# A chain of gathered weights on one core: V products as packed f32 tiles, four output banks, three bursts of small products a turn, and a shorter set-up

## Chip, core and metric

One core of one Trainium2 chip. The metric is the device time of one execution in microseconds; the kernel before has a median of 200.06 us over 3 runs (199.13 to 200.7).

## What is computed

64 sequences of 64 tokens with 512 features each pass through four residual layers. Each sequence picks its own small matrices by an index.

```
x = x + x·W_baseᵀ + scale0[e]·(((x·Wtᵀ)·A0[e]ᵀ)·B0[e]ᵀ)·Wpᵀ      # e of 4, rank 16
x = x + x·W1ᵀ    + scale1[f]·(x·A1[f]ᵀ)·B1[f]ᵀ                     # f of 8, rank 16
x = x + W2[g]ᵀ·x        # mixes the 64 rows of one sequence, g of 8
x = x + W3[h]ᵀ·x        # the same, h of 200
```

The last two layers act on the tokens and the first two on the features, so the kernel applies the token layers first. With p = (I+W2)(I+W3), the product of both token layers, and y = p applied to x, the output is y·G + (y·U)·V. Here G = (I+W_baseᵀ)(I+W1ᵀ) is one 512x512 matrix for all (the name is g01), and U (512x32) and V (32x512) hold the two rank-16 parts of that sequence's e and f.

## The kernel before

Two sequences make a pair of 128 rows; there are 32 pairs, in 8 turns of 4 (`QUAD`).

**Set-up.** Weights are loaded, transposed on TensorE (`flip`), and multiplied into g01 (four `g01_step`s), `v0`, `u0T`, `gu1`, `cross` and the tables: `u_tab` in SBUF holds U for each e and each (e, f), `v_table` in DRAM holds V's rows. Products with float32r operands keep precision by splitting each factor into a high part (written by ScalarE) and a low part (the rest, written by VectorE): three products stand for one. `wpT`, `a0T`, `b0_by`, `wt`, `v1_parts` and `v0g1_parts` are such split tiles. Every bank of PSUM serves several steps in turn (`ORDER`); `ACT_STEPS` and `DVE_STEPS` list the order of the copies on ScalarE and VectorE, and a wait names a step of these lists.

**A turn** has two halves of two pairs (`half` on each engine). On TensorE a half is a burst of small f32 products, and then the wide products of its two pairs:

- z: `z_ps` = y·U for two pairs, 16 products on column tiles of 128x32, in two partial sums (`ZR`).
- y: `mix`, 32 products on 64x64 tiles, makes y of two pairs for the next half.
- tokens (half 0 only): `token_mix`, 8 products of 64x64, makes p of the next turn's pairs in `p_ps`.
- `apply` for each pair: 12 float32r products of 512 columns (y high and low by g01 high and low), and then 2 with `z` (high and low) by `v_sel`. It ends in one of two output banks, `o_ps`, and has to wait until ScalarE has copied that bank out (`copy_out`).

ScalarE and VectorE copy y out of PSUM (`copy_y`), split it (`high_y`, `low_y`), and turn z into a high and a low part by a chain of five operations (`z_half`, `z_sum`, `z` high twice, `z` low twice). VectorE builds the operands of the token products (`add_w3`, `place_w2`: eight copies of 64x64). GpSimd copies U of two pairs into `u_sel` (`place_u`: eight copies for two pairs) and gathers W3 with one indirect DMA for each pair (`gather_w3`). SyncE loads x and fetches V: sixteen DMAs of 16 rows a turn into `v_sel` (`fetch_v`), which ScalarE then doubles (`double_v`); it stores the output by halves.

TensorE's order in a half and the fetch of V read:

```python
# in half(i, h) of TensorE
z products of (i, h)          # L888..
mix(part)                     # y of the next half
token_mix(i + 1)              # only h == 0
apply(i, 2 * h); apply(i, 2 * h + 1)
```

L733 is the line of every TensorE product (`mm`), L745, L770 and L782 are transposes; L619 is `copy_y`, L444 `high_y`, L626 `low_y`, L667 `place_w2`, L465 `copy_out`, L340 `place_u`, L330 `gather_w3`, L274 `fetch_v`.

Of the kernel before, what the change touches and what calls it, by code (L numbers as in the profile page):

```python
# [5 lines left out]
ALU = mybir.AluOpType  # L6
ACT = mybir.ActivationFunctionType
F32 = mybir.dt.float32
# [16 lines left out]
QUADS = PAIRS // QUAD  # L25
R0 = E0 * RANK
R1 = E1 * RANK
EF = E0 * E1
ZR = 4 * RANK

# [7 lines left out]
def build(nc, x, e0_ids, e1_ids, e2_ids, e3_ids, w_base, w_t, a0, b0, w_p, s0, w1, a1, b1, s1, w2, w3, out):  # L38
# [9 lines left out]
    with ctx:  # L48
# [3 lines left out]
        def sem(name):  # L52
# [3 lines left out]
        v_table = nc.dram_tensor("v_table", [R0 + R1, 2 * D], F32, kind="Internal").ap()  # L56
# [10 lines left out]
        ef_code = sb("ef_code", [1, PAIRS], I32)  # L67
        g_code = sb("g_code", [1, QUADS], I32)
        lane = sb("lane", [PART, PAIRS], I32)
        lane64 = sb("lane64", [PART, PAIRS], I32)  # L70
        w3_rows = sb("w3_rows", [PART, PAIRS], I32)

# [14 lines left out]
        v_sel = [sb(f"v_sel{u}", [PART, 2, D], F32R) for u in range(QUAD)]  # L87

        third = ExitStack()
        wpT = sb("wpT", [PART, 2, KC, D], F32R, of=third)  # L90
        third.close()
        o_sb = sb("o_sb", [PART, QUAD, D])
        yy = [sb(f"yy{u}", [PART, KC, 2, PART], F32R) for u in range(QUAD)]

        wt = sb("wt", [PART, 2, KC, D], F32R)
# [8 lines left out]
        w2_sb = sb("w2_sb", [PART, E2 // 2, SEQ])  # L104
        b0_by = sb("b0_by", [PART, 2, KC, E0, RANK], F32R)
        b0_now = sb("b0_now", [PART, KC, E0, RANK])
        b1_by = sb("b1_by", [PART, KC, E1, RANK])
        a0T = sb("a0T", [PART, 2, KC, R0], F32R)
# [7 lines left out]
        v1_parts = sb("v1_parts", [PART, 2, D], F32R)  # L116
        cross_all = sb("cross_all", [PART, E1, E0, RANK])
        cross = sb("cross", [PART, 2, EF * RANK], F32R)
        v0g1_parts = sb("v0g1_parts", [R0, 2, D], F32R)
# [10 lines left out]
        z = sb("z", [PART, 2, PART], F32R)  # L130
        z_half = sb("z_half", [ZR, 2, SEQ])
        z_sum = sb("z_sum", [ZR, 2, SEQ])
        y_all = [sb(f"y_all{n}", [PART, KC, PART]) for n in range(2)]

        y_ps = ctx.enter_context(nc.psum_tensor("y_ps", [PART, 2, D], F32))
        o_ps = [ctx.enter_context(nc.psum_tensor(f"o_ps{n}", [PART, D], F32)) for n in range(2)]
        z_ps = ctx.enter_context(nc.psum_tensor("z_ps", [PART, D], F32))
        p_ps = ctx.enter_context(nc.psum_tensor("p_ps", [PART, D], F32))
        spare_ps = [ctx.enter_context(nc.psum_tensor(f"spare_ps{n}", [PART, D], F32)) for n in range(2)]

        bank = [y_ps[:, 0, :], p_ps[:, :], y_ps[:, 1, :], spare_ps[0][:, :],
                o_ps[0][:, :], o_ps[1][:, :], z_ps[:, :], spare_ps[1][:, :]]
# [5 lines left out]
        zero_set = sem("zero_set")  # L148
# [6 lines left out]
        wt_split = sem("wt_split")  # L155
        b0_in, b1_in, w2_in = sem("b0_in"), sem("b1_in"), sem("w2_in")
        w3_in = [sem(f"w3_in{n}") for n in range(3)]
        w1_plus, wb_plus = sem("w1_plus"), sem("wb_plus")
# [6 lines left out]
        iota_set, code_step, code_set, rows_set = sem("iota_set"), sem("code_step"), sem("code_set"), sem("rows_set")  # L165
        w2_placed = sem("w2_placed")
# [3 lines left out]
        z_halved, z_summed = sem("z_halved"), sem("z_summed")  # L170
        yf_set = sem("yf_set")
        u_placed = sem("u_placed")
        z_done, zh_set, zl_set = sem("z_done"), sem("zh_set"), sem("zl_set")
        v_in = [sem(f"v_in{u}") for u in range(QUAD)]
        v_twice = sem("v_twice")
        o_done, o_set = sem("o_done"), sem("o_set")
# [8 lines left out]
        ORDER = {"g1_0": 0, "g1_1": 1, "g1_2": 2, "g1_3": 3, "wpT_0": 0, "wpT_1": 1, "wpT_2": 2, "wpT_3": 3,  # L185
# [3 lines left out]

        ACT_STEPS = ["g1_0", "wb_high_0", "g1_1", "wb_high_1", "g1_2", "g1_3", "b0_high", "wb_high_2", "wb_high_3",  # L190
                     "wpT_0", "wpT_1", "wpT_2", "wpT_3", "a1T", "a0T", "wt_high", "v0", "v0T", "v1", "v1_high",
                     "gu1T", "cross_high", "v0g1", "u0T", "gu1", "u0",
                     "g01_0", "g01_1", "g01_2", "g01_3"]
        DVE_STEPS = ["g1_0", "wb_low_0", "g1_1", "wb_low_1", "g1_2", "g1_3", "b0_low", "wb_low_2", "wb_low_3",
                     "wpT_0", "wpT_1", "wpT_2", "wpT_3", "a1T", "w2T_0", "w2T", "a0T",
                     "v0T", "v1_low", "cross", "cross_low", "v0g1", "u0T",
# [10 lines left out]
        def z_of(rows):  # L207

            return z_ps[rows, 0:2 * SEQ].rearrange("p (n t) -> p n t", n=2)

        def next_half(i, h):

            return i + (h + 1) // 2, (h + 1) % 2
# [7 lines left out]
        def _(sp):  # L221
# [10 lines left out]
            for k in range(2):  # L232
                load_wb(k)
            for h in range(2):
                sp.dma_start(wp_sb[:, 2 * h:2 * h + 2, :], wp_rows[:, 2 * h:2 * h + 2, :]).then_inc(wp_in[h], 16)
            sp.dma_start(b0_sb[:, :, :, :], b0.rearrange("e (p s) r -> p e s r", s=KC)).then_inc(b0_in, 16)
            for k in range(2, KC):
                load_wb(k)
            sp.dma_start(ids[:, 3, :], e3_ids.partition_broadcast(PART)).then_inc(e3_in, 16)
            sp.dma_start(a1_sb[:, :], a1.rearrange("f r d -> (f r) d")).then_inc(a1_in, 16)  # L240
            sp.dma_start(wt_sb[:, :, :], w_t.rearrange("(c p) d -> p c d", p=PART)).then_inc(wt_in, 16)
            sp.dma_start(w2_sb[:, :, :], w2.rearrange("(n g) c d -> (g c) n d", g=2)).then_inc(w2_in, 16)
            sp.dma_start(a0_sb[:, :], a0.rearrange("e r d -> (e r) d")).then_inc(a0_in, 16)
            sp.dma_start(b1_sb[:, :, :, :], b1.rearrange("e (p s) r -> p e s r", s=KC)).then_inc(b1_in, 16)

# [6 lines left out]
            def store_last(u):  # L252
                sp.wait_ge(o_set, QUAD * (QUADS - 1) + u + 1)
                sp.dma_start(out_rows[:, PAIRS - QUAD + u, :], o_sb[:, u, :]).then_inc(o_out[u // 2], 16)

            def store(i, h):

                sp.wait_ge(o_set, QUAD * i + 2 * h + 2)
                sp.dma_start(out_rows[:, bass.ds(QUAD * i + 2 * h, 2), :],
                             o_sb[:, 2 * h:2 * h + 2, :]).then_inc(o_out[h], 16)  # L260
# [4 lines left out]
            def fetch_v(i, u):  # L265

                wait(sp, o_done, QUAD * (i - 1) + u + 1)
                code = sp.value_load(ef_code[0:1, bass.ds(QUAD * i + u, 1)], min_val=0, max_val=(E0 * E1) ** 2 - 1)
                for b in range(2):
                    e = (code >> (5 * b)) & (E0 - 1)  # L270
                    f = (code >> (5 * b + 2)) & (E1 - 1)
                    for part, row in ((0, e * RANK), (1, f * RANK + R0)):
                        to = 32 * b + 16 * part
                        sp.dma_start(v_sel[u][to:to + RANK, :, :].rearrange("p h d -> p (h d)").bitcast(F32),  # L274
                                     v_table[bass.ds(row, RANK), :]).then_inc(v_in[u], 16)

            sp.wait_ge(setup_dve, DVE_DONE["v1_low"])
            sp.dma_start(v_table[R0:, :],
                         v1_parts[:, :, :].rearrange("p h d -> p (h d)").bitcast(F32)).then_inc(table_out, 16)
            sp.wait_ge(setup_dve, DVE_DONE["v0g1"])  # L280
            sp.dma_start(v_table[0:R0, :],
                         v0g1_parts[:, :, :].rearrange("p h d -> p (h d)").bitcast(F32)).then_inc(table_out, 16)
            sp.wait_ge(table_out, 32)
            sp.wait_ge(zero_set, 1 + QUAD)
            sp.wait_ge(code_set, 1)
            for u in range(QUAD):
                fetch_v(0, u)

            def half(i, h, loads=True):
                if loads:  # L290
                    load(i + 1 + h, 1 - h)
                for u in range(2 * h, 2 * h + 2):
                    fetch_v(i + 1, u)
                store(i, h)

            load(1, 0)
            for h in range(2):
                half(0, h)
            with sp.Fori(1, QUADS - 2) as i:
                for h in range(2):  # L300
                    half(i, h)
            for h in range(2):
                half(QUADS - 2, h, h == 0)

# [6 lines left out]
        def _(pool):  # L311
# [14 lines left out]
            def gather_w3(pairs):  # L326


                for j in pairs:
                    pool.indirect_dma_start(  # L330
                        out=w3_all[:, j, :], out_offset=None, in_=w3_flat,
                        in_offset=bass.IndirectOffsetOnAxis(ap=w3_rows[:, j:j + 1], axis=0)
                    ).then_inc(w3_in[min(j // QUAD, 2)], 16)

            def place_u(i, u):

                code = pool.value_load(ef_code[0:1, bass.ds(QUAD * i + u, 1)], min_val=0, max_val=(E0 * E1) ** 2 - 1)
                for b in range(2):
                    for part, e in ((0, (code >> (5 * b)) & (E0 - 1)), (1, ((code >> (5 * b)) & (EF - 1)) + E0)):
                        nc.gpsimd.tensor_copy(  # L340
                            u_sel[u % 2][:, :, b, RANK * part:RANK * part + RANK],
# [631 lines left out]
```

## Time and profile before

| | us |
|---|---|
| median of 3 runs | 200.06 |
| the profiled execution | 200.39 |
| its span, first to last instruction | 198.6 |
| TensorE busy in the span | 179.5 |
| VectorE / ScalarE / GpSimd busy | 97.4 / 94.3 / 71.6 |

The profile is of one execution. Times in a row are in microseconds from the start of the span, unless they are marked ns. PE is TensorE's products, PEld its weight loads, DVE VectorE, ACT ScalarE, POOL GpSimd, SP SyncE. A row of the timeline merges instructions of one kind that follow each other (x12). An f32 product that is no transpose leaves two records. The profile names tiles without their numbers: `o_ps`, `spare_ps`, `z_ps`, `p_ps` and `y_ps` are banks of PSUM, and in the set-up a row can carry the name of a bank that is lent to another step.

### The profile page before, as it was taken

The page shows a single profiled execution, that of the slowest core. Times are in us where ns is not written, and L with a number is a line of the kernel's source. Part 1 is how long each engine was busy: PE and PEld are TensorE (multiplying, and loading weights), DVE is VectorE, ACT ScalarE, POOL GpSimd, SP SyncE. Part 2 cuts the span into 40 slices and gives each one's busy share as a digit, 9 for nine tenths or more (in the row PEclk, how much of TensorE's full clock was granted, in tenths as well). Part 3 has the DMA queues.
Part 4 walks back from the last instruction along what each step waited for, and adds up shares of the span by engine and source line. Part 5 has one row for each costly group of instructions (what it writes and reads, how often), then busy time and mean ns, then how long its engine had stood idle before and what let it go on. Part 6 is the DMA issues. An engine that isn't in the chain of part 4 may idle for free.

```text
span 198.6 us, 7261 instructions
## 1 busy us (share of the span) xinstructions
PE 179.5 (90%) x2304; PEld 141.7 (71%) x2304; DVE 97.4 (49%) x232; ACT 94.3 (48%) x183; POOL 71.6 (36%) x184
## 2 busy tenths in 40 slices
PE   6799899499778969999989989998999999999992
PEld 6478476277657858787777868786787778887781
DVE  1184867855681735275255607452752556154210
ACT  2363662205625736364555546463654555564521
POOL 2625398202362117413730643174046303113000
PEclk9969999999999999999999999999999999999999
DMA  4999403032264656264737463655647382752412
GB/s 72 393 363 295 154 3 125 15 73 84 71 220 127 179 170 240 83 213 132 250 92 253 119 233 119 217 175 169 213 136 231 108 262 90 252 169 90 173 73 88
DMA packets 19081, 32.39 MB, mean 163 GB/s; under 512 B 5878, under 2 KB 5878, under 8 KB 19062
## 3 DMA queue, kind: packets, MB, share of 16 engines
q1 hardware_dynamic: 17744, 31.11, 48.7%
q0 software_dynamic: 1024, 1.05, 2.0%
q8 instruction: 8, 0.13, 0.3%
q14 instruction: 11, 0.09, 0.2%
q10 hardware_dynamic: 294, 0.01, 0.1%
HBM read 22.98 MB, written 9.18 MB: 162 GB/s over the span
## 4 chain that ended last, share of the span: by engine, by line
PE 59%; issue 11%; ACT 10%; DVE 10%; DVEq 5%; DMA 2%; another core or an unknown queue 1%; POOL 0%; ACTq 0%
PE o_ps L733 35%; PE y_ps L733 8%; PE z_ps L733 6%; DVE y_all L619 4%; PE p_ps L733 3%; ACT yy L444 3%; DVEq L667 3%; PE spare_ps L733 3%; DVE w_sel L667 2%; DMA w_sb<-in_L_cond_W_dram 2%; PE y_ps L745 2%; DVEq L657 2%; ACT z L477 1%; ACT v_sel L458 1%
## 5 line engine op out<-in xcount | busy, mean ns | idle before, releaser
L733 PE MATMUL o_ps<-g,yy 128*128 128x512 f32 x384 | 95.1, 396 | 0.0
L733 PEld LDWEIGHTS o_ps<-g,yy 128*128 128x128 f32 x384 | 70.8, 188 | 16.0
L340 POOL COPY u_sel<-u_tab 128x64 f32 x128 | 28.0, 243 | 87.0 <-PE z_ps L733 67.3
L330 POOL DMA_INDIRECT w_all<-in_L_cond_weights_dram,w_rows x32 | 31.5, 984 | 12.8 <-issue 9.6
L465 ACT ACTIVATE o_sb<-o_ps 128x512 f32<-128x512 f32 x32 | 19.1, 598 | 32.3 <-PE o_ps L733 29.5
L444 ACT ACTIVATE yy<-y_all 128x512 fp32r<-128x512 f32 x32 | 19.5, 633 | 25.4 <-DVE y_all L619 21.5
L633 DVE TENSOR_TENSOR z_sum<-z_ps,z_half 64x128 f32<-64x128 f32 x16 | 4.5, 283 | 50.2 <-ACT z_half L472 50.2
L626 DVE TENSOR_TENSOR yy<-y_all,yy 128x512 fp32r<-128x512 f32 x32 | 20.8, 691 | 2.8 <-ACT yy L444 1.6
L619 DVE COPY y_all<-y_ps 128x512 f32<-128x512 f32 x32 | 20.6, 686 | 0.5
L733 PE MATMUL o_ps<-v_sel,z 128*128 128x512 f32 x64 | 20.1, 394 | 0.0
L458 ACT ACTIVATE v_sel<-v_sel 64x512 fp32r<-64x512 f32 x32 | 18.9, 625 | 1.4 <-DMA v_sel<-v_table 0.8
L733 PE MATMUL y_ps<-p_now,x_raw 64*64 64x64 f32 x1024 | 18.9, 221 | 0.3 <-issue 0.3
L667 DVE COPY w_sel<-w2T 64x64 f32 x64 | 14.7, 229 | 7.4 <-issue 2.7
L733 PEld LDWEIGHTS y_ps<-p_now,x_raw 64*64 64x64 f32 x1024 | 16.6, 134 | 2.2 <-issue 0.8
L733 PEld LDWEIGHTS z_ps<-y_all,u_sel 128*32 128x32 f32 x512 | 8.6, 109 | 13.3 <-issue 13.3
L733 PE MATMUL z_ps<-y_all,u_sel 128*32 128x64 f32 x512 | 11.6, 222 | 6.8 <-issue 3.6
L641 DVE TENSOR_TENSOR z<-z_sum,z 32x128 fp32r<-32x128 f32 x32 | 9.2, 287 | 12.4 <-ACT z L477 11.8
L733 PEld LDWEIGHTS o_ps<-v_sel,z 128*128 128x128 f32 x64 | 12.0, 188 | 2.4
L477 ACT ACTIVATE z<-z_sum 32x128 fp32r<-32x128 f32 x32 | 9.9, 309 | 7.0 <-DVE z_sum L633 6.6
L733 PE MATMUL o_ps<-g,wb 128*128 128x512 f32 x24 | 7.0, 433 | 0.0
L450 ACT ACTIVATE p_now<-p_ps 128x256 f32<-128x256 f32 x8 | 3.1, 385 | 7.4 <-PE p_ps L733 5.2
L472 ACT ACTIVATE z_half<-z_ps 64x128 f32<-64x128 f32 x16 | 4.4, 275 | 4.1 <-PE z_ps L733 3.9
(124 smaller groups left out, 142.6 us busy)
## 6 DMA issues: line engine op xcount, KB each, us to landing
x_raw<-in_x_dram SPq DMA_DIRECT2D x16, 512.0 KB
v_sel<-v_table SPq DMA_DIRECT2D x128, 64.0 KB, 2.0
out_dram<-o_sb SPq DMA_DIRECT2D x14, 512.0 KB, 3.1
w_sb<-in_L_cond_W_dram SPq DMA_DIRECT2D x4, 256.0 KB, 4.9
wb_sb<-in_L_cond_W_base_dram SPq DMA_DIRECT2D x4, 256.0 KB, 6.4
wp_sb<-in_L_cond_Wp_dram SPq DMA_DIRECT2D x2, 512.0 KB, 6.9
wt_sb<-in_L_cond_Wt_dram SPq DMA_DIRECT2D x1, 1024.0 KB, 9.5
out_dram<-o_sb SPq DMA_DIRECT2D x4, 256.0 KB, 2.3
```

The costliest lines, as they stand in the source:

```text
L330: pool.indirect_dma_start(out=w3_all[:, j, :], out_offset=None, in_=w3_flat, in_offset=bass.IndirectOffsetOnAxis(ap=w3_rows[:, j:j + 1], a ...
L340: nc.gpsimd.tensor_copy(u_sel[u % 2][:, :, b, RANK * part:RANK * part + RANK], u_tab[:, :, bass.ds(e, 1), :].rearrange("p k a r -> p k (a r)")
L444: nc.scalar.activation(yy[u][:, :, 0, :], y_all[u % 2][:, :, :], ACT.Copy).then_inc(yh_set, 1)
L458: nc.scalar.activation(v_sel[u][ZR:, 0, :], v_sel[u][0:ZR, 0, :].bitcast(F32), ACT.Copy).then_inc(v_twice, 1)
L465: nc.scalar.activation(o_sb[:, u, :], o_ps[u % 2][:, :], ACT.Copy).then_inc(o_set, 1)
L477: nc.scalar.activation(z[rows, :, toks], z_sum[rows, :, :], ACT.Copy).then_inc(zh_set, 1)
L619: nc.vector.tensor_copy(y_all[u % 2][:, :, :].rearrange("p k (b t) -> p b k t", b=2), y_of(u)).then_inc(yf_set, 1)
L626: nc.vector.tensor_tensor(yy[u][:, :, 1, :], y_all[u % 2][:, :, :], yy[u][:, :, 0, :].bitcast(F32), ALU.subtract).then_inc(yl_set, 1)
L633: nc.vector.tensor_tensor(z_sum[:, :, :], z_of(slice(0, ZR)), z_half[:, :, :], ALU.add).then_inc(z_summed, 1)
L641: nc.vector.tensor_tensor(z[ZR + ZR // 2 * b:ZR + ZR // 2 * (b + 1), :, toks], z_sum[rows, :, :], z[rows, :, toks].bitcast(F32), ALU.subtr ...
L667: nc.vector.tensor_copy(w2_sel[rows, u, :], w2T[rows, bass.ds(g, 1), :].rearrange("p a c -> p (a c)")).then_inc(w2_placed, 1)
L733: return nc.tensor.matmul(dst, lhsT, rhs, start=start, stop=stop)
```

## The change

- **V products.** z stays f32 and is one copy, `z[:, h, :]`; there are no partial sums. V's rows are f32 and not split. After the wide products of all four pairs, `close` issues eight f32 products with K = 32, 64 output rows and 512 columns, one for each sequence of the turn. `z_rows` gives each its own 32 rows of the array and the two halves of the output its own 64 columns, so that the eight are on eight different 32x64 tiles.
- **Output banks.** Four instead of two, one for each pair of the turn; all four are copied out after `close`, two by ScalarE and two by VectorE.
- **Order of a turn.** TensorE: z of pairs 0 and 1 and tokens (right behind the close of the turn before); apply 0; y of pairs 2 and 3; apply 1; z of pairs 2 and 3 and y of the next turn's pairs 0 and 1; apply 2 and 3; close. The last turn closes between apply 2 and apply 3.
- **V fetched by gather.** GpSimd issues two indirect DMAs a turn (128 rows of 2 KB each) in place of SyncE's sixteen; `find_row_shift` and `find_v_rows` compute their row numbers on VectorE. They wait for the y products, and so do the gathers of W3, of which 17 are issued ahead (15 in the set-up) and then 3 a turn.
- **Set-up.** `wpT`, `a0T`, `b0_now` and `wt_sb` are used in f32 without splitting; v0 and u0T come from one run of f32 products on two column tiles. The high part of the first block of wb moves to VectorE, the first g01 step begins with its four high products, gu1T is computed in two parts around the transpose of v0, v0g1 moves behind gu1, the first tokens ahead of g01 step 2, and apply 0 of the first turn waits for each quarter of g01 by itself. Loads move from ScalarE's queue to SyncE's, and w2's layout changes.

```diff
-        v_table = nc.dram_tensor("v_table", [R0 + R1, 2 * D], F32, kind="Internal").ap()
+        v_table = nc.dram_tensor("v_table", [R0 + R1, D], F32, kind="Internal").ap()
...
+        def z_rows(u, b):
+            at = SEQ // 2 * (2 * (u % 2) + (b + u // 2) % 2)
+            return slice(at, at + SEQ // 2)
...
+            def fetch_v(i):
+                wait(pool, v_done, 2 * QUAD * i)
+                for h in range(2):
+                    pool.indirect_dma_start(
+                        out=v_sel[:, h, :], out_offset=None, in_=v_table,
+                        in_offset=bass.IndirectOffsetOnAxis(ap=v_rows[:, h, i:i + 1], axis=0)
+                    ).then_inc(v_in, 16)
...
-            gather_w3(range(0, QUAD))
-            pool.wait_ge(setup_act, ACT_DONE["wt_high"])
-            nc.gpsimd.tensor_tensor(wt[:, 1, :, :], wt_sb[:, :, :], wt[:, 0, :, :].bitcast(F32),
-                                    ALU.subtract).then_inc(wt_split, 1)
-            gather_w3(range(QUAD, 2 * QUAD))
-            for t in v_sel:
-                nc.gpsimd.memset(t[:, 1, :].bitcast(F32), 0.0).then_inc(zero_set, 1)
+            gather_w3(range(0, W3_FIRST - 2))
...
             for i in range(QUADS):
+                pool.wait_ge(z_done, 2 * i + 1)
+                place_u(i, 1)
+                pool.wait_ge(y_done, QUAD * i + 4)
+                fetch_v(i)
+                if i < QUADS - 1:
+                    pool.wait_ge(z_done, 2 * i + 2)
+                    place_u(i + 1, 0)
+                    first = W3_FIRST + W3_TURN * i
+                    if first < PAIRS:
+                        pool.wait_ge(y_done, QUAD * (i + 1) + 2)
+                        wait(pool, w3_more, 16 * W3_TURN * i)
+                        gather_w3(range(first, first + W3_TURN))
...
+            def turn(i, first=False):
+                if not first:
+                    for u in (0, 2):
+                        copy_out(i - 1, u)
+                copy_z(i, 0)
+                copy_p(i + 1)
+                for u in range(2, QUAD):
+                    high_y(i, u)
+                copy_z(i, 1)
+                for u in range(2):
+                    high_y(i + 1, u)
...
+            def turn(i, first=False, ahead=True, more=True):
+                if not first:
+                    for u in (1, 3):
+                        copy_out(i - 1, u)
+                pass_y(i, 1)
+                if ahead:
+                    place_w2(i + 2)
+                if more:
+                    pass_y(i + 1, 0)
+                if ahead:
+                    add_w3(i + 2)
...
+            pe.wait_ge(wt_in, 16)
             for s in range(KC):
+                mm(bank_of("u0T")[0:R0, :], b0_now[:, s, :, :].rearrange("p e r -> p (e r)"), wpT[:, s, :],
+                   s == 0, s == KC - 1)
+                last = mm(bank_of("u0T")[R0:, :], a0T[:, s, :], wt_sb[:, s, :], s == 0, s == KC - 1)
...
+            def close(last=False):
+                for u in range(QUAD):
+                    opens = last and u == QUAD - 1
+                    for b in range(2):
+                        rows, to = z_rows(u, b), slice(SEQ * b, SEQ * b + SEQ)
+                        mm(o_ps[u][to, :], z[rows, u // 2, :], v_sel[rows, u // 2, :],
+                           opens, not opens).then_inc(v_done, 1)
...
+            def turn(i, first=False, last=False):
+                reduce_ready(i, 0)
+                if not first and not last:
+                    token_ready(i + 1)
+                reduce(0)
+                if not first and not last:
+                    token_mix(i + 1)
...
+                apply(i, 0, next_ready, first)
+                mix(1)
+                if first:
+                    token_mix(1)
+                apply(i, 1)
+                reduce_ready(i, 1)
+                if not last:
+                    mix_ready(i + 1, 0)
+                reduce(1)
...
+                    mix(0)
+                    apply(i, 2)
+                    apply(i, 3, lambda: close_ready(i, 1))
+                    close()
```

## Rows read from the trace of the kernel before

**Rows 1.** The page: span, and TensorE's busy time and share.

```profile
span 198.6 us, 7261 instructions
...
PE 179.5 (90%) x2304; PEld 141.7 (71%) x2304; DVE 97.4 (49%) x232; ACT 94.3 (48%) x183; POOL 71.6 (36%) x184
```

**Rows 2.** Stretches: start:end, length, busy us (instructions) by engine, PEclk, DMA share, GB/s.

```profile
30.00:40.00 10.00, 7.22 (x37) 4.32 (x35) 7.72 (x16) 2.50 (x5) 5.22 (x8) 1.00 0.22 75
...
126.00:144.00 18.00, 17.35 (x264) 14.00 (x264) 8.62 (x24) 9.42 (x19) 7.38 (x20) 1.00 0.56 185
```

**Rows 3.** Chain that ended last (start, length, what): turns 4, 5, 6 and the end.

```profile
126.15 0.65 PE z_ps L733 x32
...
144.27 0.65 PE z_ps L733 x32
...
162.38 0.65 PE z_ps L733 x32
...
164.12 0.47 PE p_ps L733 x16
164.59 6.64 PE o_ps L733 x28
171.22 0.58 PE z_ps L733 x32
171.81 1.09 PE y_ps L733 x64
172.90 6.64 PE o_ps L733 x28
...
195.13 0.60 ACT o_sb L465
```

**Rows 4.** Timeline of turn 4: start, length, engine, line, operation, tile [idle before <-releaser].

```profile
128.29 2.59 PEld L733 LDWEIGHTS o_ps<-g,yy 128*128 128x128 f32 x12
...
131.38 2.71 PEld L733 LDWEIGHTS o_ps<-g,yy 128*128 128x128 f32 x12
...
134.25 0.94 POOL L330 DMA_INDIRECT w_all<-in_L_cond_weights_dram,w_rows  x1 [0.30 <-issue]
...
134.91 0.70 PE L733 MATMUL z_ps<-y_all,u_sel 128*32 128x64 f32 x30
...
136.12 0.30 PE L733 MATMUL z_ps<-y_all,u_sel 128*32 128x64 f32 x2 [0.50 <-issue]
136.15 0.60 ACT L465 ACTIVATE o_sb<-o_ps 128x512 f32<-128x512 f32 x1 [2.48 <-PE o_ps L733]
```

**Rows 5.** The same chain: set-up and start of turn 1.

```profile
10.37 1.65 PE z_ps L733 x3
...
17.66 0.47 PE y_ps L782 x4
...
36.58 1.97 issue
...
71.91 0.65 PE z_ps L733 x32
```

**Rows 6.** Timeline of the set-up, VectorE and GpSimd.

```profile
33.63 4.10 DVE L667 COPY w_sel<-w2T 64x64 f32 x8 [0.43 <-issue]
34.20 1.94 POOL L369 MEMSET v_sel<- 128x512 f32 x4
```

**Rows 7.** Page, costliest groups (count, busy us, mean ns), and the software DMA queue.

```profile
L340 POOL COPY u_sel<-u_tab 128x64 f32 x128 | 28.0, 243 | 87.0 <-PE z_ps L733 67.3
L330 POOL DMA_INDIRECT w_all<-in_L_cond_weights_dram,w_rows x32 | 31.5, 984 | 12.8 <-issue 9.6
...
L619 DVE COPY y_all<-y_ps 128x512 f32<-128x512 f32 x32 | 20.6, 686 | 0.5
...
L667 DVE COPY w_sel<-w2T 64x64 f32 x64 | 14.7, 229 | 7.4 <-issue 2.7
...
q0 software_dynamic: 1024, 1.05, 2.0%
```

More of the change, by code:

```diff
@@ L25 @@
 QUADS = PAIRS // QUAD
+W3_FIRST = 17
+W3_TURN = 3
 R0 = E0 * RANK
@@ L263, in _ @@
                 load(0, h)
[L265 to L275, printed above, removed]
@@ L285, in _ @@
[L285 to L294, printed above, removed]
-            load(1, 0)
-            for h in range(2):
-                half(0, h)
+            sp.wait_ge(setup_act, ACT_DONE["v1"])
+            sp.dma_start(v_table[R0:, :], v1[:, :]).then_inc(table_out, 16)
@@ L299, in _, with turn @@
+            sp.wait_ge(setup_act, ACT_DONE["v0g1"])
+            sp.dma_start(v_table[0:R0, :], v0g1[:, :]).then_inc(table_out, 16)
+            load(1, 0)
+            load(1, 1)
+            load(2, 0)
+            def turn(i, loads=2):
+                for h in range(2):
+                    store(i - 1, h)
+                    if loads > h:
+                        load(i + 1 + h, 1 - h)
             with sp.Fori(1, QUADS - 2) as i:
-                for h in range(2):
-                    half(i, h)
@@ L302, in _ @@
-            for h in range(2):
-                half(QUADS - 2, h, h == 0)
+                turn(i)
+            turn(QUADS - 2, 1)
+            turn(QUADS - 1, 0)
             for u in range(QUAD):
@@ new lines, in copy_out @@
+                nc.scalar.activation(o_sb[:, u, :], o_ps[u][:, :], ACT.Copy).then_inc(o_set, 1)
+            def turn(i, first=False):
[7 more added lines that the diff above has]
+                copy_z(i, 1)
+                for u in range(2):
+                    high_y(i + 1, u)
+            read("v0g1", v0g1[:, :], bank_of("v0g1")[0:R0, :])
@@ L500, in _ @@
-            for h in range(2):
-                half(0, h)
-            with act.Fori(1, QUADS - 1) as i:
-                for h in range(2):
-                    half(i, h)
-            for h in range(2):
-                half(QUADS - 1, h, last=True)
+                if t == 0:
+                    high_y(0, 1)
+            turn(0, first=True)
+            with act.Fori(1, QUADS - 1) as i:
+                turn(i)
+            for u in (0, 2):
+                copy_out(QUADS - 2, u)
+            copy_z(QUADS - 1, 0)
@@ L888, in half @@
-            def half(i, h, first=False, last=False):
-                to, part = next_half(i, h)
-                more = not (last and h == 1)
+                    if first:
+                        pe.wait_ge(setup_dve, DVE_DONE[f"g01_{k}"])
+                    mm(o_ps[u][:, :], yy[u][:, k, 0, :], g01[:, 0, k, :], k == 0 and not behind_v, False)
+                    mm(o_ps[u][:, :], yy[u][:, k, 0, :], g01[:, 1, k, :], False, False)
+                    if k == KC - 1 and ready is not None:
+                        ready()
```

478 lines of the change are left out of this document (231 added, 247 removed), and 6 rows, old and new, of the table ORDER.

## The prediction

> **What bounds the kernel now.** I read the page first: TensorE is busy 90% of a span of 198.6 us [rows 1], so what counts is its own work and the gaps in it. The stretches say where the gaps are: from 30 to 40 us it works 7.22 of 10, while an inner turn is filled to 17.35 of 18 [rows 2]. The chain gives the shape of a turn. Turn 6 runs without a gap: token work 0.47, z 0.65 and 0.58, y 1.09 twice, and twice 28 wide products in 6.64, from 162.38 to 179.54, which is 17.16 us [rows 3]. Turn 4 takes 144.27 − 126.15 = 18.12 us for the same work. Its timeline shows most of the 0.96 us: 30 z records run, then nothing for half a microsecond, and the last 2 begin at 136.12, when ScalarE also first sees a result that had been waiting; the last gather of the turn ended 0.9 us before [rows 4]. I call this the pause, at 0.55 us. The remaining 0.4 us is lost at the turn's start, where z waits behind the token products for VectorE's eight copies. TensorE enters turn 1 at 71.91 [rows 5], so set-up and turn 0 cost as much as four smooth turns.
>
> **Prices.** The first weight loads of two pairs stand 131.38 − 128.29 = 3.09 us apart, for 14 wide products (512 columns, f32r), so one costs 0.221. The second 14 last until z at 134.91, 3.53 us: leaving the wide products for a burst of small tiles costs 0.44 [rows 4]. Twelve wide products are thus 2.65. A small f32 product of 64 columns leaves two records. z (16 products on four column tiles) takes 0.58, y (32 on four 64x64 tiles) 1.09: 0.51/16 = 0.032 a product. Tokens (8 products on two tiles) take 0.47, 0.059 each [rows 3]. Half the tiles, half the pace: tiles work side by side, and a product holds its tile for about 0.118 to 0.128.
>
> **The turn afterwards.** Of the 56 wide products 8 go: −8 × 0.221 = −1.77. What replaces them is `close`: eight f32 products of 512 columns, each on its own 32x64 tile. At eight times the columns one holds its tile 8 × 0.118 to 8 × 0.128, 0.94 to 1.02 us. No row has 32-row tiles or eight at once. If all eight run together the close is 1.0; in two rounds 2.0; one after another 8.0. I take 1.0, because the nearest rows, tokens, y and z, all show as many tiles at work as there are. The third burst costs one more exit, 0.44, and a little for splitting z from y (0.58 − 16 × 0.032 = 0.07). A turn is then 17.16 − 1.77 + 1.0 + 0.44 + 0.07 = 16.9.
>
> Does anything else end last in it? Counted from the end of a close: ScalarE empties bank 0 in 0.6, under z and tokens (1.05), so the first pair finds it free, with 0.3 to spare for signals; the others have longer. The first pair runs until 4.1, y until 5.3, the second pair until 8.4, z and y until 10.1, two pairs until 15.8, close until 16.9. VectorE needs four passes of 0.69 [rows 7] after each y and has 5.0 and 6.8 us; the eight copies of `place_w2` (8 × 0.229) now stand between the two and are a turn early, which removes the 0.4 us at the turn's start. The z path's sums and halves (ACT z_half, DVE z_sum, four splits) become one copy whose result is due only at the close. GpSimd places eight blocks in 2 us at 243 ns each and issues five gathers at 0.98 + 0.30 [rows 7], about 11 us of 16.9. The v gathers start at 5.3, are issued by 8.0 and are due at 15.8; they have 7.8 us to land. The waits put ahead of GpSimd's gathers queue only its own later work: `place_u` for the next turn, issued from 9.2 to 12, due at 17.
>
> The pause: the gathers move with it. The last v gather ends near 8.0, so a pause ending 0.9 later falls on the z burst that starts at 8.4, half covered; the last weight gather ends near 15.5, and its pause falls into the close, whose products are long. Bounds are 0 and 2 × 0.55 a turn; I take 0.3, half of one.
>
> **Set-up and turn 0.** TensorE's present course: first g01 step at 10.37, first Wp transposes at 17.66, a wait of 1.97 at 36.58, turn 1 at 71.91 [rows 5]. Afterwards, with 0.69 a VectorE pass, 0.6 a ScalarE pass and 0.5 four transposes:
> - VectorE makes wb's first high part itself, so step 0 starts at 9.4 with four products and resumes at 10.8 after the low part of g1; two steps end at 15.2 instead of 17.66. `find_row_shift`'s ten small operations lie in VectorE's idle time before 8.6.
> - Transposes of Wp, A1, A0 and w2 end at 18.7. The merged f32 product (v0 and u0T, two column tiles, four rounds of 0.94) replaces 24 wide products (5.3): 19.0 to 22.8. `wt` has no split any more (GpSimd's pass and its wait go).
> - v1, gu1T in two halves around v0T, cross: 28.0. VectorE adds seven operations of 0.2 for `v_rows` and has cross at 28.7; splitting it ends 30.1. Under that TensorE does gu1 and v0g1 until 31.4, then u0 and the `up` products until 34.1.
> - VectorE's eight w2 copies cost 4.10 beside GpSimd's memset [rows 6] and held v0g1 and u0T behind them, hence the wait of 1.97. Memset and order go; at 2.5 with their code load they end at 33.0, and `up` passes at 35.8.
> - TensorE: tokens, g01 step 2, y, step 3: 34.2 + 0.6 + 2.65 + 1.2 + 2.65 = 41.3. GpSimd's 15 gathers (1.28 each, from 17) end at 36.2 and its first eight blocks at 38.7, in time.
> - Turn 0: VectorE's last low part of g01 comes at 44.3 (w2 copies, adds, two y copies, then six passes), so the first pair ends at 45.4; y and tokens 47.0, second pair 50.1, z and y 51.8, two pairs 57.5, close 58.5.
>
> **Sum.** 58.5, six turns of 16.9 = 101.4, the last turn 16.9 − 0.47 − 1.09 + 0.5 (close between its last pairs) = 15.8, pauses 7 × 0.3 = 2.1: 177.8. The tail of copy and store stays 198.6 − 195.13 = 3.5 [rows 3]: a span of 181.3. The profiled execution took 200.39, 1.8 more than its span: 183.1. Its time lies 0.3 above the median of 200.06: **182.7 us**. Of the 17 us, 13.4 are won before turn 1.
>
> **Rivals.** (a) The close runs in two rounds: eight turns × 1.0 more, 190.7. The Trainium skill (TensorEngine Tiling (Array Packing), Restrictions and Gotchas) says that different row tiles cannot write one PSUM bank at the same time. In this close two row tiles share each of the four banks, so by that rule only four products run at once, which is this case. Against it, the token products also sit on two row tiles with one bank: one at a time, eight of them would take 8 × 0.118 = 0.94, and they take 0.47. (b) The close runs one product after another, 8.0 instead of 1.0: 8 × 7 = 56 more, 239. It ends above the time before as soon as a close costs 1.0 + 17.4/8 = 3.2. For it speaks only that in-order issue of long products, two records each, shows in no row; against it z and y. (c) The v gathers land late. Software descriptors moved 1.05 MB in 2.0% of 16 engines' span [rows 7], 64 engine-us, 16.5 MB per engine-ms; half a megabyte a turn needs 2 us on sixteen engines, 32 on one. Beyond 7.8 every microsecond adds to each turn; on four engines, 8 us, nothing is lost yet. On one, 24 us a turn. Against it, nothing now waits for a gather in an inner turn, though these have a whole turn to land. (d) The gain of the set-up is smaller: the two halves of the merged product do not overlap (+3.8), the early steps run at the pace of the 1.65 us for three products at 10.37 (+2), VectorE's row is longer: about 188.
>
> **Chances.** Forecast 0.68; (a) 0.11; (b) 0.03; (c) 0.03; (d) 0.15. The forecast's own range, from no pause to two a turn (−2.1, +5.6) and 2 us of set-up either way, is 178.6 to 190.3; where the third burst's exit is hidden (−0.44 a turn, 3.5 in all) it reaches down to 176 with part of these. The range 176 to 191 takes in (a) and (d) and leaves out (b), (c) and mixes of several cases. A measurement of this kernel can tell about 1% from no change. Faster by over 1%: 0.93; within 1%: 0.02; slower: 0.05.
>
> **What would show it.** First z burst of turn 0 near 41 and turn 1 entered near 58.5; inner turns of 16.9 to 17.2 from z to z; the records of the close beginning within 0.1 us of each other and ending 1.0 us later; no idle time before the first pair of a turn; v_sel landed before 15.8 in its turn. A close of 2 us, z or close waiting for v_sel, or TensorE waiting for VectorE before `up` or g01 for longer than given would make it wrong.

## The result, and the profile after

The changed kernel takes 190.87 us (median of 10 runs, 189.64 to 193.26); the kernel before takes 199.94 in the runs beside it. The ratio is 0.957, interval 0.953 to 0.961: 9 us faster, where 17 were forecast. The profiled execution took 190.31 and spans 188.2.

From the page of the changed kernel: the span and TensorE's row, as in [rows 1], and the granted clock in 40 slices of 4.7 us.

```profile
span 188.2 us, 6435 instructions
PE 174.3 (93%) x2360; PEld 130.9 (70%) x2360; DVE 90.9 (48%) x213; ACT 48.6 (26%) x97; POOL 79.9 (42%) x194
PEclk9999999657999999999999999999999999999999
```

TensorE is fuller than before, but its granted clock dips in the eighth to tenth slice, 33 to 47 us: in the set-up. The chain that ended last (start, length, what), as in [rows 3, 5]; `issue` is time in which an engine waited for nothing that the profile shows:

```profile
28.24 7.26 another core or an unknown queue
...
35.60 0.70 DVE cross_all L541
...
43.74 3.55 PE o_ps L739 x12
47.29 0.85 PE y_ps L739 x46
48.14 0.33 issue
48.47 0.36 PE y_ps L739 x4
...
50.36 2.94 PE o_ps L739 x12
...
69.73 0.58 PE z_ps L739 x32
...
79.61 6.71 PE o_ps L739 x40
86.32 0.73 PE z_ps L739 x31
...
185.11 0.60 ACT o_sb L477
```

Two things are to be seen. From 69.73 on a turn has hardly a gap: the first lasts 86.32 − 69.73 = 16.59 us, and turns 1 to 5 take 16.65 in the mean, where 16.9 and a pause of 0.3 were forecast. But turn 1 begins at 69.73, not at 58.5, and the 7.26 us ahead of `cross_all` have no releaser that the profile knows (`remote` in a row of the timeline). The sum closes: turn 1 is 11.2 late, turns 1 to 7 take 115.4 instead of 119.3, the tail 3.1 instead of 3.5. That is 6.9 us above the forecast span of 181.3.

The timeline of the changed kernel (start, length, engine, line, operation; in brackets the idle time before it and what ended it), at the wait and at the first close:

```profile
28.15 0.94 POOL L316 DMA_INDIRECT w_all<-in_L_cond_weights_dram,w_rows  x1 [0.30 <-issue]
...
28.62 3.03 PE L739 MATMUL y_ps<-g,v0T 128*64 128x512 f32 x12
...
35.60 0.69 DVE L541 TENSOR_TENSOR cross_all<-z_ps,owner 128x512 f32<-128x512 f32 x1 [7.36 <-remote]
...
68.61 1.11 PE L739 MATMUL o_ps<-v_sel,z 32*64 32x512 f32 x16
```

VectorE ends its own row of `find_v_rows` at 28.24, and TensorE's `cross` products begin at 26.87 and last 1.53; so `cross_all` could begin near 28.7, as forecast. It begins at 35.60. TensorE runs on until 31.65 and then stands too. GpSimd issues one gather after another from 17.50 to 36.57. The close, on the other hand, is as forecast: its 16 records, two for each product, take 1.11 us in all; eight begin within 0.05 us of each other (68.61 to 68.66), and the other eight 0.48 later.

Stretches of the changed kernel (busy us and instructions of PE, PEld, DVE, ACT, POOL; then PEclk, DMA share, GB/s), as in [rows 2]:

```profile
31.50:35.50 4.00, 0.14 (x1) 0.00 (x0) 0.00 (x0) 0.00 (x0) 2.92 (x4) 0.90 0.08 25
...
37.70:42.00 4.30, 3.46 (x7) 2.32 (x8) 3.28 (x12) 1.34 (x3) 0.00 (x0) 0.50 0.13 30
```

In four microseconds only GpSimd works, and the DMA engines are 8% busy, so it is no lack of bandwidth. After this idle time TensorE's granted clock is 0.50, the 1.2 GHz level, and its products take longer.

### The profile page after: what moved, and what is told of

Same layout as the page of the kernel before. It is cut to its first block, busy times and chain, and to the rows that moved or that the text cites. A ratio compares the mean times of both kernels' runs of the same rounds, so it can differ in the third digit from the quotient of the medians.

```text
span 188.2 us, 6435 instructions
## 1 busy us (share of the span) xinstructions
PE 174.3 (93%) x2360; PEld 130.9 (70%) x2360; DVE 90.9 (48%) x213; ACT 48.6 (26%) x97; POOL 79.9 (42%) x194
## 4 chain that ended last, share of the span: by engine, by line
PE 77%; SPq 8%; another core or an unknown queue 4%; DMA 3%; DVE 3%; issue 2%; ACT 1%; DVEq 0%
PE o_ps L739 57%; PE y_ps L739 11%; PE z_ps L739 5%; PE p_ps L739 3%; DMA ids<-in_itok_B_dram 3%; SPq L248 2%; SPq L227 1%; SPq L230 1%; SPq L235 0%; SPq L244 0%; DVE cross L546 0%; DVE cross_all L541 0%; DVE v_rows L527 0%; DVE v0T L541 0%
## 5 line engine op out<-in xcount | busy, mean ns | idle before, releaser
L325 POOL DMA_INDIRECT v_sel<-v_table,v_rows x16 | 15.8, 987 | 20.7 <-PE y_ps L739 18.3
L676 DVE COPY o_sb<-o_ps 128x512 f32<-128x512 f32 x15 | 9.7, 687 | 21.3 <-PE o_ps L739 21.3
L668 DVE COPY w_sel<-w2T 64x64 f32 x64 | 12.9, 201 | 14.0 <-issue 7.7
L441 ACT ACTIVATE o_sb<-o_ps 128x512 f32<-128x512 f32 x16 | 8.7, 595 | 27.5 <-PE o_ps L739 27.5
L739 PE MATMUL o_ps<-g,wb 128*128 128x512 f32 x48 | 12.7, 414 | 0.5 <-ACT g L385 0.4
L739 PEld LDWEIGHTS o_ps<-g,wb 128*128 128x128 f32 x48 | 9.2, 199 | 3.2 <-ACT g L385 0.6
L739 PE MATMUL o_ps<-v_sel,z 32*64 32x512 f32 x128 | 8.9, 613 | 0.0
L435 ACT ACTIVATE z<-z_ps 128x64 f32<-128x64 f32 x16 | 3.7, 229 | 11.4 <-PE z_ps L739 11.4
L739 PE MATMUL p_ps<-w_now,w_sel 64*64 64x64 f32 x128 | 5.9, 235 | 0.0
L739 PEld LDWEIGHTS p_ps<-w_now,w_sel 64*64 64x64 f32 x128 | 4.8, 145 | 1.2 <-DVE u_tab L541 0.7
```

The costliest lines, as they stand in the source:

```text
L325: pool.indirect_dma_start(out=v_sel[:, h, :], out_offset=None, in_=v_table, in_offset=bass.IndirectOffsetOnAxis(ap=v_rows[:, h, i:i + 1], ...
L435: nc.scalar.activation(z[:, h, :], z_ps[:, 0:SEQ], ACT.Copy).then_inc(z_set, 1)
L441: nc.scalar.activation(o_sb[:, u, :], o_ps[u][:, :], ACT.Copy).then_inc(o_set, 1)
L668: nc.vector.tensor_copy(w2_sel[rows, u, :], w2T[rows, bass.ds(g, 1), :].rearrange("p a c -> p (a c)")).then_inc(w2_placed, 1)
L676: nc.vector.tensor_copy(o_sb[:, u, :], o_ps[u][:, :]).then_inc(o_set_dve, 1)
L739: return nc.tensor.matmul(dst, lhsT, rhs, start=start, stop=stop)
```

## Experiments: where the 11 us are lost

**gap8** stops GpSimd after eight gathers, until `cross` is split.

```diff
-            gather_w3(range(0, W3_FIRST - 2))
+            gather_w3(range(0, 2 * QUAD))
+            pool.wait_ge(setup_dve, DVE_DONE["cross_low"])
+            gather_w3(range(2 * QUAD, W3_FIRST - 2))
```

> GpSimd stops after 8 of the 15 gathers of the set-up and goes on when VectorE has split cross. Theory G (the unbroken run of gathers keeps VectorE from starting cross: it waits 7.36 us, from 28.24 to 35.60, although its data are there at 28.4): cross begins before 29.5, TensorE's clock doesn't fall, turn 1 is entered 8 to 11 us earlier (59 to 62), the time is 180 to 183. Rival V (VectorE's own row computation ahead of cross is what it waits for) and rival W (a real event about 35.5): cross begins at 35 again, the time stays near 191.

188.78 us, ratio 0.951 (0.943 to 0.959). Its timeline:

```profile
26.60 0.94 POOL L316 DMA_INDIRECT w_all<-in_L_cond_weights_dram,w_rows  x1 [0.30 <-issue]
...
27.65 0.60 ACT L387 ACTIVATE v0T<-y_ps 128x512 fp32r<-128x512 f32 x1 [3.25 <-PE y_ps L741]
...
30.77 0.69 DVE L543 TENSOR_TENSOR cross_all<-z_ps,owner 128x512 f32<-128x512 f32 x1 [0.32 <-PE z_ps L741]
...
43.78 0.38 ACT L430 ACTIVATE p_now<-p_ps 128x256 f32<-128x256 f32 x1 [7.41 <-remote]
```

The 7 us ahead of `cross_all` are gone, but the 180 to 183 of theory G did not come. A wait of 3.25 ends 0.11 after the eighth gather, and behind the second row of gathers (33.11 to 41.55) ScalarE starts `p_now` only at 43.78, after 7.41 us without work, though its token products ended at 38.4. The wait goes with the gathers; moving them moved it.

**vlate** puts VectorE's row numbers behind the split of `cross`.

```diff
-            find_v_rows()
             dve.wait_ge(ident2_set, 5)
...
             low(cross[:, 1, :], ...)
+            find_v_rows()
```

> find_v_rows moves behind the split of cross; the gathers stay. Rival V: cross begins at about 28.5 (when TensorE has it) and the time falls to 180 to 183. Theory G: cross still begins at 35 or later, or the same wait stands at another place of VectorE before 36; the time stays within 2 us of 190.9.

190.46 us (one run): `cross_all` begins at 38.91 after an idle time of 8.68. VectorE's added operations are not the cause.

**now3** has no gathers ahead of the loop. Zeros stand in their place, so W3 is left out for the first 17 pairs.

```diff
-            gather_w3(range(0, W3_FIRST - 2))
+            nc.gpsimd.memset(w3_all[:, 0:W3_FIRST, :], 0.0).then_inc(w3_zero, 1)
...
-            gather_w3(range(W3_FIRST - 2, W3_FIRST))
```

> Leaves out the 17 gathers of W3 ahead of the loop (one memset of zeros takes their place, so turns 0 to 4 mix with the identity alone there). Theory H (while GpSimd issues gathers, TensorE's signals reach the other engines late; the marker of the probe saw cross 8 us late, and the wait moved to other signals in the other runs): no engine waits for TensorE's finished work in the set-up, cross begins within 0.5 us of TensorE's last product of it, the z burst of turn 0 comes near 42 and turn 1 is entered at 58 to 60; the time is 179 to 182. Rival W (a signal of TensorE is late there for a reason of its own): turn 1 at 66 to 70, 188 to 191.

178.82 us (one run), a span of 176.7. Its chain:

```profile
28.84 0.70 DVE cross_all L540
...
34.39 0.68 PE p_ps L738 x16
35.07 2.99 PE o_ps L738 x12
...
58.52 0.58 PE z_ps L738 x32
```

`cross_all` at 28.84 and turn 1 at 58.52: within 0.2 us of the forecast of 28.7 and 58.5. All of the delay of turn 1 hangs on the gathers. It splits by comparing the two chains: 35.60 − 28.84 = 6.8 us of wait; from `cross_all` through the tokens and the 12 wide products behind them 11.69 us instead of 9.22, 2.5 more at the lower clock; and the y burst from 47.29 to 50.36 takes 3.07 instead of 1.09, 2.0 more, beside the last two gathers of the set-up (47.19 to 49.40).

**probe** adds one small VectorE operation ahead of `cross_all`, which waits for nothing, and one on ScalarE that waits for the same TensorE product.

```diff
             find_v_rows()
+            nc.vector.memset(mark_dve[:, :], 0.0)
...
+            act.wait_ge(setup_ps, place["cross"] + 1)
+            nc.scalar.activation(mark_act[:, :], ident[:, 0:16], ACT.Copy)
```

> Two markers, the order otherwise as it is: a small memset on VectorE without a wait right behind find_v_rows, and a small copy on ScalarE that waits for TensorE's signal of cross alone. If TensorE's signal itself is late, both VectorE and ScalarE's marker start at about 35.5 and the memset runs at 28.3. If only VectorE is held, ScalarE's marker runs at 28.5 and the memset tells whether VectorE can issue at all (28.3) or not (35.5). Time as the changed kernel, 190.9 within 1.5.

188.68 us (one run). Its timeline:

```profile
29.54 0.07 DVE L626 MEMSET mark_dve<- 128x16 f32 x1
...
38.00 0.21 ACT L417 ACTIVATE mark_act<-ident 128x16 f32<-128x16 f32 x1 [9.27 <-remote]
38.07 0.69 DVE L545 TENSOR_TENSOR cross_all<-z_ps,owner 128x512 f32<-128x512 f32 x1 [8.46 <-remote]
```

VectorE's mark runs at once and both waiting operations start together 8 us late. I first read this as TensorE's signal (the semaphore that says that its product is done) coming late. One mark was too few to carry that, as the next run shows.

**marks** gives VectorE 48 operations that wait for nothing, and ScalarE 16 that wait only for the eighth of them.

```diff
             find_v_rows()
+            for n in range(48):
+                last = nc.vector.memset(mark_dve[:, n, :], 0.0)
+                if n == 7:
+                    last.then_inc(mark_set, 1)
...
+            act.wait_ge(mark_set, 1)
+            for n in range(16):
+                nc.scalar.activation(mark_act[:, n, :], ident[:, 0:16], ACT.Copy)
```

> 48 small memsets on VectorE behind the rows of the V fetch (VectorE is free from 28.2 and cross_all begins at 35.60 in the changed kernel), the eighth of which signals ScalarE, which then runs 16 small copies; neither row waits for TensorE. Theory S (only TensorE's signals come late while GpSimd gathers): the memsets follow each other without a gap at about 0.07 us each, from 28.2 to about 32, ScalarE begins its copies within 0.1 us of the eighth memset and runs them without a gap at about 0.2 each, and cross_all still begins at 35 to 39. Theory I (the waiting engines themselves are not fed with instructions while GpSimd gathers, and the signal is in time): the memsets or the copies break off after some of them and go on only after 34. Theory A (all signals between engines come late): ScalarE's first copy begins several microseconds after the eighth memset. Time 188 to 192 by each.

190.61 us (one run). Its timeline:

```profile
28.09 0.94 POOL L319 DMA_INDIRECT w_all<-in_L_cond_weights_dram,w_rows  x1 [0.31 <-issue]
...
28.24 0.46 DVE L629 MEMSET mark_dve<- 128x16 f32 x17
28.51 1.80 ACT L419 ACTIVATE mark_act<-ident 128x16 f32<-128x16 f32 x16 [0.88 <-DVE mark_dve L629]
...
29.20 0.07 DVE L629 MEMSET mark_dve<- 128x16 f32 x1 [0.51 <-issue]
...
35.58 0.94 POOL L319 DMA_INDIRECT w_all<-in_L_cond_weights_dram,w_rows  x1 [0.30 <-issue]
...
39.16 0.53 DVE L629 MEMSET mark_dve<- 128x16 f32 x20 [0.63 <-issue]
39.70 0.69 DVE L547 TENSOR_TENSOR cross_all<-z_ps,owner 128x512 f32<-128x512 f32 x1
```

Seventeen memsets run in 0.46 us. Then ten times one or two come, after idle times of 0.51 to 1.34 us, though they wait for nothing; 2.6 us after the last gather the remaining twenty run in 0.53, and `cross_all` follows at once. For VectorE theory I holds: it is not handed its next instructions. ScalarE's sixteen copies ran without a gap (28.51 to 30.31), so this run does not show the same of ScalarE; its long waits are those of the other runs. Theory S falls, as the memsets need no signal. Theory A falls for the one signal tested: VectorE's reached ScalarE within 0.1 us of the eighth memset, beside a gather. Nor does a running gather as such hold VectorE, for the first seventeen memsets all ran during one (28.09 to 29.03).

The Trainium skill (Runtime: NRT & Kernel Launch, Instruction fetch mechanics) says that an engine's sequencer fetches the next block of instructions while it runs the current one, and that the cost of crossing from block to block is mostly hidden. In this run something was not hidden, but a slow fetch is not shown: the trace has no transfer on its instruction queues between 28 and 40 us, nor beside the broken bursts of the run ungated (below) at 93 and 111 us. Which engines these queues serve the trace does not say, so whether instructions were loaded late or decoded late stays open.

**warm** was to keep TensorE at work through the wait.

```diff
+            for _ in range(40):
+                nc.tensor.transpose(bank[1][:, 0:PART], ident[:, :], ident[:, :])
             free_bank("u0")
```

> 40 transposes of 128x128 on TensorE into a free bank, behind the products of v0g1, where TensorE stood idle from 31.6 to 36.35; they need 40 x 0.155 = 6.2 us and end near 38. Their results are not used. Theory C (the slow steps between 36 and 43 come from the granted clock of 0.50, which fell because TensorE stood still): the clock stays at 1.00 through 31.5 to 43, token products and g01 step 2 take 0.68 and 2.95 instead of 1.05 and 3.55, cross_all to the tokens takes about 5.6 instead of 7.1, and turn 1 starts about 2.4 us earlier for the same cross_all: 187 to 189.5. Theory G (the gathers slow these steps): no gain, 190 to 192.

195.16 us, ratio 0.975 (0.967 to 0.982): slower than the changed kernel, and neither theory's number. The stops fell elsewhere: ScalarE began `v0T` only 4.2 us after its products (25.4 to 29.58), and then `gu1T` was late, and VectorE's `cross_all` too (38.91, though its products end at 33.2). By the first two TensorE stood idle for 4.08 and 3.48 us ahead of the 40 transposes, and these themselves then stood on the chain for 4.37. From the chain and two stretches of this kernel:

```profile
37.77 4.77 PE y_ps L739 x12
42.54 4.37 PE p_ps L980 x40
```

```profile
37.70:42.30 4.60, 4.60 (x13) 2.46 (x12) 2.29 (x6) 1.11 (x2) 0.00 (x0) 0.53 0.00 0
42.30:47.00 4.70, 4.70 (x46) 4.62 (x43) 0.95 (x5) 0.59 (x1) 0.00 (x0) 1.00 0.12 28
```

It still answers the second question. From 37.7 to 42.3 no gather runs, the clock is 0.53 after TensorE stood still, and the twelve products of `v0g1` take 4.77 us instead of 3.03; once the clock is 1.00, the 2.4 GHz level, tokens and the wide products behind them (49.2 to 52.8) take 0.61 and 2.97. In gap8 the row of these wide products, beside gathers and at a clock of 1.00, is 3.04 long, and in the changed kernel 3.62. So the slow steps after the wait are the clock's, not the gathers'.

## Experiments: the loop

**burst2** drops the third burst in all turns but the first.

```diff
                 reduce(0)
+                if not first:
+                    mix(1)
...
-                apply(i, 0, next_ready, first)
-                mix(1)
+                apply(i, 0, next_ready if first else None, first)
                 if first:
+                    mix(1)
```

> Turns 1 to 7 put y of pairs 2 and 3 into the burst of z and tokens: two bursts a turn, as before the change. By the prediction's price of the third burst (0.44 for leaving the wide products and 0.07 for the split) a turn falls from 16.65 to 16.1 to 16.2, 3.5 us in all: 187.4. Rival: the exit costs nothing or the banks come free too late: no change, 190.9; the set-up's wait is untouched by either.

186.94 us, ratio 0.944 (0.936 to 0.953). Its chain, one turn:

```profile
85.22 0.65 PE z_ps L739 x32
...
87.43 5.66 PE o_ps L739 x24
...
94.77 6.71 PE o_ps L739 x40
```

The next turn begins at 101.57, so a turn is 16.35, against 16.65 in the mean of the changed kernel: the third burst costs 0.3, not the 0.44 + 0.07 of the forecast. The same 24 wide products take 5.66 alone and 6.71 with the close: it costs 1.05.

**ungated** drops GpSimd's waits for the y products ahead of the loop's gathers.

```diff
-                pool.wait_ge(y_done, QUAD * i + 4)
                 fetch_v(i)
...
-                        pool.wait_ge(y_done, QUAD * (i + 1) + 2)
```

> The changed kernel without GpSimd's waits for the y products ahead of the gathers of the loop. Theory H: gathers then run beside the first y burst and the signals of z and y come late; VectorE's copies have slack of 3 us, so a turn grows by 0 to 1 us: 191 to 197. Rival: the waits do nothing, 190.9.

203.34 us, ratio 1.021 (1.005 to 1.037): the whole gain is gone. Its timeline in one turn:

```profile
92.39 0.98 POOL L325 DMA_INDIRECT v_sel<-v_table,v_rows  x1 [0.43 <-issue]
...
92.86 1.13 PE L737 MATMUL y_ps<-p_now,x_raw 64*64 64x64 f32 x46
93.67 0.94 POOL L325 DMA_INDIRECT v_sel<-v_table,v_rows  x1 [0.30 <-issue]
...
94.37 0.36 PE L737 MATMUL y_ps<-p_now,x_raw 64*64 64x64 f32 x6 [0.37 <-issue]
...
95.10 0.46 PE L737 MATMUL y_ps<-p_now,x_raw 64*64 64x64 f32 x12 [0.37 <-issue]
...
95.49 3.01 PE L737 MATMUL o_ps<-g,yy 128*128 128x512 f32 x12
```

A burst of 64 records that holds no wait breaks off after 46. Six come at 94.37 and the last twelve from 95.10, 0.73 us later, and the wide products follow 0.9 us after the second gather. The burst takes 2.63 instead of 1.09, and a turn 18.1 instead of 16.6. The expectation of 191 to 197 had only late signals in it; here TensorE's own products break off, with the gathers as the only difference. The y burst of the set-up in the changed kernel breaks off the same way, into 46 and three times six, 0.76 us apart.

I read this as the stop of marks, now on TensorE. Six records in 0.73 us are 0.12 each, and a wide product needs 0.22, so at that pace the stop would not show in wide products, as the 3.04 of gap8 bears out. That is what the waits on the y products buy: the gathers run under wide products.

## Experiments: other ways to load W3

**spw3** lets SyncE load the first 17 pairs with plain DMAs, two for each pair, and **spw3_burst2** does so with the bursts of burst2.

```diff
+            for j in range(W3_FIRST):
+                for b in range(2):
+                    e = sp.value_load(ids[0:1, 3, 2 * j + b:2 * j + b + 1], ...)
+                    sp.dma_start(w3_all[SEQ * b:SEQ * b + SEQ, j, :], ...)
             sp.wait_ge(setup_act, ACT_DONE["v1"])
...
-            gather_w3(range(0, W3_FIRST - 2))
```

> The same 17 pairs of W3 are loaded by SyncE, two plain DMAs of 16 KB each with the row from a register, in place of GpSimd's gathers ahead of the loop; nothing is left out. Theory H: GpSimd's descriptor work is what holds the signals, so this is as fast as with no gathers: 179 to 183. Rival T (the transfers themselves or their completion signals hold TensorE's signals, whoever issues them): 188 to 191.

> SyncE's loads of W3 and the two-burst order together. Theory H and the price of the third burst (0.5 a turn): 176 to 179. If the two gains are the same time won twice: 180 to 183.

200.77 us, ratio 1.007 (1.001 to 1.012), and 199.46, ratio 1.004 (1.000 to 1.008). SyncE loads the same rows from 20 us on, and `cross_all` begins at 28.43, on time: it is GpSimd's gathers that hold it up, not the transfers of W3. The Trainium skill (DMA: Bandwidth & Descriptors, SWDGE vs HWDGE vs iDMA) says that descriptors of GpSimd's DMAs are made by software on GpSimd and those of SyncE's by hardware; the trace agrees so far that `cross_all` was late only beside the former. But each plain DMA, with the load of its row number into a register, takes SyncE 1.24 us, 34 of them 42 us, and the stores of `v_table` stand behind them. The waits of spw3, longest first:

```profile
POOL u_sel L344 <- DMA v_table<-v0g: 25.8, 1, 25.8
...
PE z_ps L744 <- POOL u_sel L344: 12.9, 1, 12.9
```

GpSimd waits for `v_table` ahead of the next `place_u`, and TensorE for that. The cure moved the queue to SyncE, so the 179 to 183 expected did not come.

**mend** splits the work: four gathers on GpSimd, done before 23 us; pairs 4 to 11 on SyncE around the stores of `v_table`; the rest four a turn. **mend2** adds the bursts of burst2.

```diff
-W3_FIRST = 17
-W3_TURN = 3
+W3_FIRST = 12
+W3_TURN = 4
...
+            load_w3(1)
             sp.wait_ge(setup_act, ACT_DONE["v1"])
             sp.dma_start(v_table[R0:, :], v1[:, :]).then_inc(table_out, 16)
+            load_w3(2)
...
-            gather_w3(range(0, W3_FIRST - 2))
+            gather_w3(range(0, QUAD))
```

> Nothing left out. W3 ahead of the loop: 4 gathers on GpSimd while TensorE runs the f32 product of v0 and u0T (no other engine needs a signal of it then), pairs 4 to 11 by SyncE's plain loads, which held no signal in the run before but cost 1.2 us each, placed around the stores of v_table; from turn 0 on 4 gathers a turn. Theory H: the set-up runs as without gathers, turn 1 is entered at 58 to 60, 179 to 182. If gathers beside any TensorE work cost the same: 185 or more.

> The same with two bursts a turn. The two-burst run alone showed inner turns of 16.4 instead of 16.65; with that 2 us less than the run beside it: 177 to 180. If the two gains are one: as the run beside it.

184.32 us, ratio 0.929 (0.918 to 0.939), and 179.96, ratio 0.904 (0.898 to 0.911). Turn 1 of mend begins at 58.12, as without gathers, and here nothing is left out. But four gathers a turn are one too many. The timeline of mend:

```profile
92.71 0.94 POOL L326 DMA_INDIRECT w_all<-in_L_cond_weights_dram,w_rows  x1 [0.30 <-issue]
93.09 0.63 PE L748 MATMUL z_ps<-y_all,u_sel 128*32 128x64 f32 x26
94.57 0.39 PE L748 MATMUL z_ps<-y_all,u_sel 128*32 128x64 f32 x6 [0.84 <-issue]
```

The fourth gather ends at 93.65, in the z burst, and z stands 0.84 us until 0.92 after that end: the pause of [rows 4].

**mend_3** and **mend2_3** keep 17 pairs ahead and three a turn, with SyncE loading pairs 4 to 16 between its other work.

```diff
+            load_w3(range(4, 8))
             sp.wait_ge(setup_act, ACT_DONE["v1"])
             sp.dma_start(v_table[R0:, :], v1[:, :]).then_inc(table_out, 16)
+            load_w3(range(8, 10))
...
+            load_w3(range(12, 15))
             load(1, 1)
+            load_w3(range(15, W3_FIRST))
```

> As the run mend, but SyncE loads pairs 4 to 16 and the loop gathers 3 pairs a turn as in the changed kernel. In mend the fourth gather of a turn ended 1.2 us later and z of the next turn stood still for 0.8 us, until 0.9 us after that gather's end. Theory H': a burst of small products stands still until 0.9 us after the last gather, so three gathers, which end 1.2 us sooner, leave inner turns of 16.6 again: 179 to 181. If the pause comes from something else in mend: 184 again.

> The same in two bursts. Three gathers end under the wide products here too: the 0.3 to 0.5 us that stood before z in five turns of mend2 go, 177 to 179, and this is the fastest. If the pause has another cause: 180.

179.03 us, ratio 0.896 (0.888 to 0.905), and 176.70, ratio 0.883 (0.875 to 0.891): the fastest of all, 14 us below the changed kernel's 190.87. The chain of mend2_3, one turn of 16.40 us:

```profile
76.85 0.65 PE z_ps L751 x32
...
93.12 0.14 issue
93.25 0.65 PE z_ps L751 x32
```

## Why the prediction was wrong, and where it was right

- **The step that failed** is the line of the set-up that said of the 15 gathers that they "end at 36.2 and its first eight blocks at 38.7, in time". They do end in time (36.57), but they were priced as GpSimd's time alone. With the two gathers behind them they cost VectorE, ScalarE and TensorE 11.2 us before turn 1: 6.8 of wait, 2.5 of lower clock after it, and 2.0 of a y burst broken by the last two. Without them turn 1 begins as forecast (58.52).
- **The pause** was in view: [rows 4] show a z burst that stops after 30 records and resumes 0.9 us after a gather. I took it for a fixed 0.55 a turn and asked only where in a turn it would fall, not what the same gathers do in a row of fifteen, while engines wait for each other. The value of 0.3 a turn was too high too: in the small bursts of turns 1 to 7 TensorE never pauses for more than 0.2. In the two turns that are about 0.15 longer, a gather of 1.31 or 1.18 us instead of 0.94 pushed the end of the last one to within 0.25 us of the z burst (86.19 and 119.40); elsewhere it ends 0.7 us or more ahead of it. The long wait, too, could be seen before the change, in turn 0: four gathers end at 60.17, and ScalarE begins `p_now` 1.04 us later, at 61.21, though its token products ended at 57.9. The chain of the kernel before has it:

```profile
58.55 2.64 another core or an unknown queue
```

- **The turn** held: 16.6 against 16.9 and 0.3. The close cost 1.05 (forecast 1.0), the third burst 0.3 (0.5), and no turn waited for `v_sel`. The first pair of a turn found its bank free but in the last turn, which has no token products in front and waited 0.35 for it. Turns 1 to 7 gave back 3.9 us of the loss.
- **Rivals.** (a) is out, the close runs in one round: sixteen records from 68.61 to 69.72, with two row tiles on each bank. By the rule of the Trainium skill (TensorEngine Tiling (Array Packing), Restrictions and Gotchas) it would have taken 2.0; the measurement decides. (b) is out by the same 1.1 us, and (c) as no product waited for `v_sel`. (d) has the right place, a smaller gain in the set-up, but none of its reasons: the merged product's halves overlap (19.3 to 22.9 us), and VectorE's row ends at 28.24. Its size of 188 was near by luck, as none of its terms is what happened. By the same luck the time lies within the range of 176 to 191, which was drawn that wide for (a) and (d).
- **Open** is why an engine gets no instructions while GpSimd gathers, and why the stop ends now 0.1 to 2.7 us after the last gather of a row (gap8, mend, probe, marks, vlate), now before its end (the changed kernel: 35.60 against 36.57). That it is one and the same stop on VectorE, ScalarE and TensorE is argued from their timing; only marks (VectorE) and the broken bursts (TensorE) show it on work that waits for nothing.

## What to carry to other kernels

A row of gathers on GpSimd was a cost to every engine here, not to GpSimd alone. So put it where the others run few, long instructions, and end it about 1 us before a burst of small products (0.9 in mend and ungated). A stop of several engines without a releaser, beside a busy GpSimd and idle DMA engines, is the sign to look for; a row of operations that wait for nothing tells a late signal from missing instructions. Where the gathers must be early, some of them can go to SyncE, as long as no store that another engine waits for stands behind them.

## What the runs showed of the hardware that I had not expected

- While GpSimd issued indirect DMAs, VectorE ran one or two memsets each 0.7 or 1.4 us after a first seventeen (marks), and TensorE went on with six records after the first 46, and with more 0.73 us later (ungated). No wait and no signal was involved.
- A small edit moves the stop: with 40 products added to TensorE's program behind it, `v0T` and `gu1T` came late too, and not `cross_all` alone (warm). A change of VectorE's order made `v0T` late in the same way (vlate, 4.5 us).
- A DMA of 64 rows addressed by a register took SyncE 1.24 us to issue (spw3), of which 0.47 is the DMA's own instruction and the rest goes to the row number and the address made from it. That is about as long as a gather of 128 rows takes GpSimd (0.94 + 0.30).
